# Routing of an image group cut into pieces that run inside the attention of the next group

### Which function is being tuned?

```python
h = tok(x)                                   # 64 images, 169 tokens each, 128 channels
# attention, two softmaxes over 8 heads, their difference, then:
o = o.transpose(0, 2, 1).reshape(b, s, d)
xc = o.transpose(0, 2, 1).reshape(b, G, d // G, s)       # group norm of an image, G = 4
xn = ((xc - mu) * rsqrt(var + EPS)).reshape(b, d, s) * gn_w + gn_b
h = h + (xn.transpose(0, 2, 1) @ out_w.T + out_b)
# mixture of 16 experts, two for each token
xf = layernorm(h).reshape(-1, D)
probs = softmax(xf @ W_gate); top_g, top_i = top_k(probs, 2)
h = h + sum_over_experts(gate_e * (gelu(xf @ W1e) @ W2e))
```

### What does the change do?

The two phases become one function with one loop. An image's iteration on each engine has places (`early`, `middle`, `late`, `first`, `second`) where a piece of the routing of the group before it runs: the first half of a group's routing (norms, projection, residual, transposes) in the eight images behind it, the second half (logits, choice, places) in the next eight, the scatters after that. All of its matmuls write the projections' bank `bx`, between the projections of two images. The loop goes on after the last image without attention (iterations 64 to 91). The order of the attention's own steps in the loops is changed too; the addition of the output bias goes from VectorE to GpSimd; there is one `xn` where there were two; the expert weights are loaded into the space of `xt` once the last group is normalised, and no longer at the start of routing.

```diff
@@ PE loop @@
-            for b in range(-1, B + 2):
-                score(b, 0)
-                weigh(b - 2, 2)
-                weigh(b - 2, HP)
-                score(b, 1)
-                turn(b - 1, (0, 1))
-                queries(b + 1)
-                score(b, 2)
-                keys(b + 1)
-                turn(b - 1, (2, 3))
-                score(b, 3)
-                weigh(b - 1, 0)
-                score(b, 4)
-                turn(b - 1, (4, 5))
-                values(b + 1)
+            def first(b):
+                second_empty(b - 1)
+                if 0 <= b + 2 < B:
+                    pe.wait_ge(s_qe, b + 3)
+                g, i = window(b), b % GB
+                if i == 0:
+                    if window(b, 1) is not None:
+                        logits(window(b, 1), 0)
+                elif g is None:
+                    return
+                elif i == 1:
+                    stats(g)
+                elif i in (3, 4):
+                    project(g, 2 * (i - 3))
+                elif i in (6, 7):
+                    upend(g, 2 * (i - 6))
...
+            for b in range(-2, LAST):
+                turn(b, (0, 1))
+                score(b + 1, 1)
+                queries(b + 2)
+                score(b + 1, 2)
+                first(b)
+                weigh(b, 0)
+                turn(b, (2, 3))
+                keys(b + 2)
+                score(b + 1, 3)
+                score(b + 1, 4)
+                second(b)
+                turn(b, (4, 5))
+                weigh(b, 2)
+                score(b + 2, 0)
+                values(b + 2)
+                weigh(b, HP)
@@ ACT loop @@
+            for b in range(-2, LAST):
                 exps(b, 3)
                 evict(b - 1, (4, 5))
                 exps(b, 4)
                 values(b + 1)
                 exps(b + 1, 0)
+                queries(b + 2)
                 evict(b, (0, 1))
                 exps(b + 1, 1)
                 exps(b + 1, 2)
+                early(b)
+                keys(b + 2)
+                evict(b, (2, 3))
+                late(b)
@@ DVE loop @@
+            def early(b):
+
+                g, past_g, i = window(b), window(b, 1), b % GB
+                if past_g is not None:
+                    if i == 1:
+                        less_top(past_g, 1)
+                    elif i == 2:
+                        gate_which(past_g)
+                    elif i == 3:
+                        place_out(past_g)
+                if g is not None:
+                    if i == 4:
+                        residual(g, 1)
+                    elif i == 5:
+                        residual(g, 3)
+                        token_stat(g, 2)
+                        token_stat(g, 3)
+                    elif i == 6:
+                        token_norm(g, 1)
...
+            for b in range(-2, LAST):
+                early(b)
+                combine(b, 0)
+                reduce(b + 1, 0)
+                invert(b, 1)
+                combine(b, 1)
+                reduce(b + 1, 1)
+                put(b - 1)
+                invert(b, 2)
+                reduce(b + 1, 2)
+                image_stat(b - 1)
+                middle(b)
+                invert(b + 1, 0)
+                reduce(b + 1, 3)
+                combine(b, 2)
+                reduce(b + 1, 4)
+                late(b)
@@ POOL loop @@
+            for b in range(-3, LAST):
+                image_power(b)
+                spread(b + 2)
+                scale_tails(b)
+                widen(b)
+                token_power(b)
+                send(b, slice(0, 1))
+                wrap(b + 2)
+                spread_tails(b + 2)
+                send(b, slice(1, 4))
+                add_bias(b)
                 fetch(b + 3)
```

More of the change, by code:

```diff
@@ L593, in attention_phase @@
         ix = sb("ix", [128, H, HD])
+        gnw = sb("gnw", [128, 2])
+        gmean = sb("gmean", [128, 128])
+        ow = sb("ow", [128, D])
+        ob = sb("ob", [TT, D])
+        gw = sb("gw", [128, E])
+        iota_e = sb("iota_e", [TT, E])
+        region = sb("region", [TT, E])
+        dest = sb("dest", [TT, TPG, K])
+        tile_no = sb("tile_no", [1, MTILES])
+        pre = sb("pre", [TT, 2, TT], BF16)
+        half = sb("half", [128, TPG])
+        pad = sb("pad", [PT, ROW])
+        st = sb("st", [128, GB, 6])
@@ new lines, in attention_routing_phase @@
+        mv = sb("mv", [128, GB, 2])
+        mm = sb("mm", [128, GB])
+        ms = sb("ms", [128, GB, 2])
+        var = sb("var", [128, GB])
+        rstd = sb("rstd", [128, GB])
+        scale = sb("scale", [128, GB])
+        shift = sb("shift", [128, GB])
+        xn = sb("xn", [128, GB, NT])
+        tst = sb("tst", [TT, TPG, 6])
+        tmv = sb("tmv", [TT, TPG, 2])
+        tvar = sb("tvar", [TT, TPG])
+        trstd = sb("trstd", [TT, TPG])
+        rows = [sb(f"rows{u}", [TT, TPG, K, ROW]) for u in range(2)]
@@ new lines, in attention_routing_phase @@
+        x2t = sb("x2t", [128, TPG, TT])
+        logit = sb("logit", [TT, TPG, E])
+        top = sb("top", [TT, TPG])
+        gate = sb("gate", [TT, TPG, E])
+        gsum = sb("gsum", [TT, TPG])
+        best = sb("best", [TT, TPG, 8])
+        which = sb("which", [TT, TPG, 8], U32)
+        whichf = sb("whichf", [TT, TPG, K])
+        hot = sb("hot", [TT, TPG, K, E])
+        hot16 = sb("hot16", [TT, TPG, E], BF16)
+        place = sb("place", [TT, 2, TPG, E])
+        base = sb("base", [TT, TPG + 1, E])
@@ L594, in attention_phase @@
+        slotf = sb("slotf", [TT, TPG, K])
+        slot = [sb(f"slot{u}", [TT, TPG, K], U32) for u in range(2)]
+        cnt = sb("cnt", [1, E], I32)
+        ntile = sb("ntile", [1, E])
+        cum = [sb(f"cum{i}", [1, E]) for i in range(2)]
+        skip = sb("skip", [1, E])
+        tab = sb("tab", [1, MTILES])
+        padrow = sb("padrow", [1, E], I32)
+        past = prob[0:1, :, :, :].rearrange("p a s n -> p (a s n)")[:, 0:MTILES * E].rearrange("p (m e) -> p m e", e=E)
         bx = ps("bx", [128, 512])
+        cy = bx[0:TT, :].rearrange("p (t d) -> p t d", d=D)
@@ L622, in attention_phase, with window @@
         s_o = sem("o")
+        s_init = sem("init")
+        s_hb = sem("hb")
+        s_ist = sem("ist")
+        s_stat, s_statp = sem("stat"), sem("statp")
+        s_ms = sem("ms")
+        s_var, s_rstd = sem("var"), sem("rstd")
+        s_shift = sem("shift")
+        s_xn = sem("xn")
+        s_cy = sem("cy")
+        s_h = sem("h")
+        s_ts = sem("ts")
+        s_tvar, s_trstd = sem("tvar"), sem("trstd")
+        s_x2 = sem("x2")
+        s_id = sem("id")
+        s_x2b = sem("x2b")
+        s_xp, s_xpe = sem("xp"), sem("xpe")
+        s_lg = sem("lg")
+        s_sub = sem("sub")
+        s_exp = sem("exp")
+        s_hot = sem("hot")
+        s_pf, s_place = sem("pf"), sem("place")
+        s_slot = sem("slot")
+        s_step = sem("step")
+        s_sc2 = [sem("sc0"), sem("sc1")]
+        s_pad, s_padw = sem("pad"), sem("padw")
+        s_w = sem("w")
+        XF = 4
+        CHUNKS = [range(4 * k, min(4 * k + 4, TPG)) for k in range(XF)]
+        HALVES = (range(0, 8), range(8, TPG))
+        LAST = GB * (NG + 2) + 12
+        def window(b, back=0):
+            g = b // GB - 1 - back
+            return g if 0 <= g < NG else None
         NS = len(STAGES)
@@ L644, in _ @@
             ins.then_inc(s_zero, 1)
+            pool.memset(half[:, :], -0.5)
+            pool.memset(pad[:, 0:D], 0.0)
+            pool.memset(pad[:, D:ROW].bitcast(U32), NOWHERE)
+            pool.memset(base[:, :, :], 0.0).then_inc(s_init, 1)
+            pool.wait_ge(s_init, 1)
             pool.wait_ge(s_zero, 1)
@@ L708, in scale_tails, with add_bias @@
                                        ALU.mult, ALU.mult).then_inc(s_sc, 1)
-            for b in range(-3, B + 2):
-                widen(b - 1)
-                wrap(b + 1)
+            def add_bias(b):
+                g, k = b // GB, b % GB - 4
+                if not (0 <= g < NG and 0 <= k < XF):
+                    return
+                tiles = hid[:, g * TPG + CHUNKS[k][0]:g * TPG + CHUNKS[k][-1] + 1, :]
+                pool.tensor_tensor(tiles, tiles, ob[:, :].unsqueeze(1).broadcast_to([TT, len(CHUNKS[k]), D]), ALU.add)\
+                    .then_inc(s_hb, 1)
@@ new lines, in image_power, with token_power @@
+            def image_power(b):
+                g = window(b)
+                if g is None or b % GB != 2:
+                    return
+                pool.wait_ge(s_var, g + 1)
+                pool.tensor_tensor(rstd[:, :], var[:, :], half[:, 0:GB], ALU.pow).then_inc(s_rstd, 1)
+            def token_power(b):
+                g = window(b)
+                if g is None or b % GB != 5:
+                    return
+                pool.wait_ge(s_tvar, g + 1)
+                pool.tensor_tensor(trstd[:, :], tvar[:, :], half[0:TT, :], ALU.pow).then_inc(s_trstd, 1)
@@ new lines, in send @@
+            def send(b, part):
+                g, n = divmod(b - 2 * GB - 5, GB)
```

(190 more changed lines are left out.)

466 lines of the change are left out of this document (106 added, 360 removed).

### Where does the old version spend its time?

The page is one execution under the profiler, slowest core; times in us unless marked ns, Lnnn a source line. Parts: engine busy times, 40 slices in busy tenths (PEclk is TensorE's granted clock), DMA queues, the critical chain, the costliest instruction groups (busy, mean ns, idle before and its releaser), DMA issues. The chain is left out here.

```text
span 1785.0 us, 42417 instructions
## 1 busy us (share of the span) xinstructions
PE 1271.1 (71%) x11735; PEld 1093.5 (61%) x11735; DVE 1250.5 (70%) x4433; ACT 1147.2 (64%) x4619; POOL 943.2 (53%) x1466
## 2 busy tenths in 40 slices
PE   4777767999999999999999964343431089999400
PEld 3776756777777777777877753342331078888400
DVE  4998955888888888888888867666766133333167
ACT  3575746999999999999999952111210067766300
POOL 2444424444444444444444422878787657777454
PEclk8999877999999999999999985555555589999755
DMA  4111000000000000000000020111111133333376
GB/s 154 54 42 33 1 1 9 2 2 2 2 2 2 2 2 2 2 3 2 2 2 2 2 78 31 35 38 36 35 36 48 45 86 101 101 93 96 75 176 167
DMA packets 70260, 71.53 MB, mean 40 GB/s; under 512 B 12597, under 2 KB 60810, under 8 KB 69952
## 3 DMA queue, kind: packets, MB, share of 16 engines
q1 hardware_dynamic: 46616, 41.57, 8.6%
q0 software_dynamic: 12544, 22.29, 4.2%
q10 hardware_dynamic: 10920, 5.54, 1.2%
HBM read 40.43 MB, written 29.88 MB: 39 GB/s over the span
## 5 line engine op out<-in xcount | busy, mean ns | idle before, releaser
L892 ACT ACTIVATE a_prob<-a_bs,a_nmax 128x169 f32<-128x169 f32 x1408 | 601.6, 640 | 4.1 <-DVE a_nmax L941 4.1
L892 ACT ACTIVATION_READ_ACCUMULATOR a_prob<-a_bs,a_nmax 128x1 f32 x1408 | 544.6, 446 | 0.0
L941 DVE TENSOR_REDUCE a_nmax<-a_bs 128x2 f32<-128x338 f32 (+1 forms) x640 | 317.4, 537 | 101.4 <-PE a_bs L773 98.8
L973 DVE SCALAR_TENSOR_TENSOR a_att<-a_prob,a_rcp 128x169 f32<-128x169 f32 x704 | 273.7, 446 | 0.5 <-POOL a_prob L707 0.5
L1148 POOL DMA_INDIRECT routed_rows<-r_rows,r_slot x208 | 221.7, 1066 | 72.7 <-issue 71.5
L773 PE MATMUL a_bs<-a_kf,a_qp 32*128 32x169 f32 x2048 | 218.7, 332 | 35.3 <-ACT a_prob L892 33.2
L1563 DVE COPY e_wc<-k_weights 128x512 f32 x184 | 80.2, 436 | 200.2 <-PE e_yp L1513 113.9
L902 ACT ACTIVATE a_flip<-a_bt 128x384 f32<-128x384 f32 x384 | 216.7, 742 | 4.3 <-PE a_bt L785 4.3
L1580 POOL DMA_INDIRECT expert_rows<-e_ys,e_xin x184 | 182.0, 989 | 67.9 <-issue 37.5
L773 PEld LDWEIGHTS a_bs<-a_kf,a_qp 32*128 32x128 f32 x2048 | 152.6, 187 | 85.2 <-ACT a_prob L892 59.1
L317 PE MATMUL t_yp<-t_w,t_norm 128*104 128x128 f32 x1040 | 134.3, 294 | 46.9 <-DVE t_norm L178 46.9
(11 more groups left out here) (192 smaller groups left out, 2890.0 us busy)
## 6 DMA issues: line engine op xcount, KB each, us to landing
e_xin<-routed_rows SPq DMA_DIRECT2D x184, 64.5 KB, 1.9
c_yin<-expert_rows SPq DMA_DIRECT2D x8, 1352.0 KB
t_raw_p<-in_x_dram SPq DMA_DIRECT2D x16, 338.0 KB
out_dram<-c_res ACTq DMA_DIRECT2D x8, 676.0 KB
t_raw_d<-in_x_dram SPq DMA_DIRECT2D x16, 312.0 KB
k_weights<-in_w_dram SPq DMA_DIRECT2D x1, 4096.0 KB, 12.0
routed_rows<-r_rows,r_slot POOLq DMA_INDIRECT x208, 2.4
expert_rows<-e_ys,e_xin POOLq DMA_INDIRECT x184, 2.2
```

Source lines behind the costliest of these rows:

```text
L892: ins = act.activation(prob[:, a, t, :], bank_of(n, u)[:, s * NT:(s + 1) * NT], ACT.Exp, bias=nmax[:, a, t:t + 1], accum_out=rsum[:, a, t: ...
L941: dve.tensor_reduce(nmax[:, a, slots[0]:slots[-1] + 1], bank_of(n, u)[:, 0:m * NT].rearrange("p (s n) -> p s n", n=NT), AX.X, ALU.max, neg ...
L973: ins = dve.scalar_tensor_tensor(out=att[:, t // 2, at:at + NT], in0=scaled, scalar=factor, in1=plain, op0=ALU.mult, op1=ALU.add)
```

### What were the times without the change?

| | |
|---|---|
| time, median of 3 runs (range) | 1787.37 us (1786.75 to 1792.23) |
| the profiled execution: its time, its span | 1786.85 us, 1785.0 us |
| last output of attention put (start) | 1058.0 us |
| first expert tile transposed (start) | 1430.8 us |
| busy share of the span | PE 71%, DVE 70%, ACT 64%, POOL 53% |

### What was predicted before the run?

The prediction took ScalarE to set attention's pace before and VectorE to limit it with routing. It summed 1787 - 373 + 150 + 113 = 1677 us, 8 times in 10 between 1630 and 1735.

### Faster or slower?

New time over old: 1.0048, so close to no change.

The changed kernel takes 1802.66 us (median of 20 runs, 1784.61 to 1811.73) against 1791.66 us (20 runs, 1785.77 to 1797.9) in the same comparison. The ratio, estimated from the fast runs alone and not as that of the two medians, is 1.0048 with a 95% interval of 1.0025 to 1.007: slower, by half a per cent. The profiled execution took 1798.98 us.

What follows compares the result with a forecast made beforehand.

Steps and rivals of the forecast that it cites:

- routing's own phase: Between attention's last output and the first expert tile: the change removes these 373 us.
- a tail of routing behind it: After attention: the last group's chain, 26 scatters (39 us) and 14 us to the first expert tile, about 113 us.
- the 150 us: In attention: slowdown from six groups running both routing halves inside it and one its first half, 6 x 23 + 12.
- VectorE's 107 us of work in eight images: In attention with routing: VectorE's 107 us against ScalarE's 102 makes VectorE the limit; eight images take 116 to 120 us.
- GpSimd's scatters fit: In attention: GpSimd, with 43 us of its own and 40 of scatters, fits.
- The other side: In attention: waits for bank and GpSimd make images with a piece 17.5 us, not 14.5; kernel 1842 us; chance of slower 0.08.

### Why was the prediction wrong?

The prediction was 1677 us, from 1787 - 373 + 150 + 113: the time before, less routing's own phase, plus a slower attention, plus a tail of routing behind it. Measured were 1802.66 us against 1791.66 before, so slower. The term that failed is the 150 us by which attention was to slow down. It rested on VectorE's 107 us of work in eight images becoming the limit, so that eight images would take 116 to 120 us; with both halves of routing they took 131 to 138. Attention slowed by 253.4 us (747.5 to 1000.9 from first to last output), which is all that the overlap gave back (251.1 us between the last output and the first expert tile).

Main cause: routing's pieces stand on VectorE in lumps of up to 5 us. Behind them come late both attention's own steps (the combinations of the two softmaxes) and the reading that empties the PSUM bank which attention's projections and routing share. PE pauses for about 2 us, and after most such pauses its clock is granted at half, 1.2 in place of 2.4 GHz, for 3 to 10 us, in a stage where PE is busy in 90 of 100 us. To price this, the pieces' VectorE time was put as dummy additions into the old program, with the new order of attention's steps and routing still a phase of its own. Spread evenly, attention took 843.7 us. In the lumps of the changed kernel it took 952.1, with the clock down to 0.90. With the same lumps, and PE's pauses filled by idle matmuls (whose output nobody reads), it took 890.5, with the clock at 1.00. The lumps thus cost 108 us there, 62 of them through the clock.

That the real pieces do the same shows in the changed kernel without PE's waits for the shared bank: PE still paused 20 times for more than 1.5 us in forty images (25 with the waits), now 18 times for a late combination, and the clock stayed at 0.90. What the clock costs in the changed kernel itself is not shown: idle matmuls in its own pauses brought the clock from 0.90 to 0.96, but attention only from 1000.9 to 991.9 us, and they added about 95 us of work to PE (395 at 0.24 us, an estimate).

The pieces begin at the ninth image, so the account of the changed kernel is taken from the ninth output of attention to the last (in us, each line the stretch in one trace of one kernel, and what it adds to the line above; the changed kernel's 20 times range over 27 us, so the lines with the half clock are firm only to about that):

| | stretch | adds |
|---|---|---|
| the kernel before | 651.3 | |
| new order of attention's steps alone | 708.9 | 57.6 |
| and VectorE's extra time as dummy additions, spread evenly | 735.5 | 26.6 |
| and in lumps, PE's pauses filled | 776.2 | 40.7 |
| and PE's pauses left (half clock) | 828.9 | 52.7 |
| the changed kernel (also routing's work on PE, ScalarE and GpSimd, and the bank) | 895.8 | 66.9 |

The first eight images add 8.9 us, nearly all through the order (8.5 with the order alone). The lumps with the clock make 93 us of the 253, the new order 66. Of the last 67 us, 17 went when PE no longer waited for the shared bank to be emptied (attention 983.5 in place of 1000.9). For the other 50 the work that routing adds on PE is the likely reason: its matmuls keep PE busy for 64.8 us of the changed kernel's attention. That this work costs that time is argued; no run took it away. That the dummy lumps stand for the real ones in size rests on equal places and times, not on a run that evens out the real pieces.

Point by point:

- That routing's phase ends the kernel for 373 us, and that most of it can be hidden: right. The tail was put at 113 us and measured 121.7.
- That VectorE, with 107 us of work in eight images, sets the pace: wrong. Its work was right (109.5 measured), but eight images took 131 to 138 us from the seventeenth on, with VectorE idle for a fifth of that. The step from a sum of eight images to their time took the average for what counts. Only the old program with the dummy additions spread evenly behaved so: 108 us for eight, VectorE 103 us busy.
- That attention itself goes on as before under a new order of its steps: put at nothing without a reason, and it cost 66 us: the kernel before with this order alone took 1854.22 us, 1.1 us more for each image. The diff showed the loops rewritten on all four engines; the old order had ScalarE at 100 of 100 us and nothing to win.
- That the clock stays at 1.00: taken over from attention before, and not named. PE was busy in 96 of 100 us there, so it was nearly as full as ScalarE; routing's matmuls had been paid in a stage where PE was idle two thirds of the time. In the changed kernel the clock was at 0.50 for 6.8 us behind a pause of 2.44 us. The Trainium skill, "TensorE: Matmul & The Clock Gate", Part 1, gives the two levels and says that they follow how busy the engine has recently been. The Trainium skill, "TensorE: Matmul & The Clock Gate", section "A second HAM failure mode: psum-queue depth-cycling", tells of a kernel in which short, frequent idle times between groups of matmuls made the clock swing between the two. This trace agrees, with 24 half-clock stretches in forty images.
- GpSimd's scatters fit, as forecast: 79 us busy in 138. There is little to spare: when PE's other pauses were filled, four in forty images were waits for GpSimd's copy of the next input, of up to 3.5 us.
- The other side was named: the engines coupled by waits, 17.5 us for an image with a piece. Measured were 16.3 to 17.3 in the groups of eight from the seventeenth image on, so its size was near. Its waits were only in part the right ones: 18 of 25 long pauses in forty images were waits for the bank to be emptied, but attention without these waits was only 17 us shorter, and no pause over 1.5 us was for GpSimd. It was given one chance in twelve, and nothing in the prediction says what a pause of PE costs.

### What carries over to other kernels?

Here PE, VectorE and ScalarE were each over 85% busy in the stage that took the work, and such work has to be cut evenly as well as made to fit in sum. The same 26 us of dummy VectorE additions in eight images (64 of 0.41 us) added 3 us to 104.8 when spread evenly and 17 us in lumps. Before such a move, look for the engine that cannot afford a pause. For PE the pause was paid a second time through the clock, and idle matmuls a little shorter than the pause took part of that back (122.0 to 114.3 us for eight images with dummy lumps). Idle matmuls longer than the pause (3.39 us for 2.44 in the changed kernel) stood in the way. Price a reordering that comes along with an overlap by itself: here it took a quarter of the gain.

### What did the runs show of the hardware?

- Single pauses of PE of 1.4 to 3.2 us, in attention where PE was busy in about 90 of 100 us, were mostly followed by half clock, for 3.4 to 13.7 us at a time. Over forty images (17th output of attention to the 57th) the changed kernel had 25 pauses over 1.5 us and 24 half-clock stretches, 160 of 672 us. Not every long pause was followed by one. Over the same images three kernels had neither: the kernel before with only the new order, the one with dummy additions spread evenly as well, and the one with dummy lumps and filled pauses. Their longest pauses were 0.5, 1.0 and 0.9 us.
- A pause was not the only way to the half clock. Three of the 24 stretches, of 3.4 us each, came without a pause over 0.8 us in the ten microseconds before, two of them right behind routing's logits, 16 matmuls in the trace that are 16 columns wide. At one of them, where the granted clock fell to 0.50 at 1199.4 us, six transposes that had taken 0.87 us just before took 1.48 behind the logits. Why was not tested.

```profile
1193.62 0.87 PE L949 MATMUL a_bt<-k_ident,a_att 128*128 128x128 f32 x6
...
1196.90 1.64 PE L1014 MATMUL a_bx<-a_gw,a_x2t 128*104 128x16 f32 x16
1198.46 0.63 PE L973 MATMUL a_bo<-a_flip,a_va 128*32 128x128 f32 x8
...
1199.24 1.48 PE L949 MATMUL a_bt<-k_ident,a_att 128*128 128x128 f32 x6
```

- Busy time and mean duration of ScalarE depend on how it is fed. The lines give, behind the count, the busy time in us and the mean duration in ns of attention's exponentials and of the reads of their sums, first in the kernel before, where ScalarE was 100% busy, then in the changed one, with the same instructions:

```profile
L892 ACT ACTIVATE a_prob<-a_bs,a_nmax 128x169 f32<-128x169 f32 x1408 | 601.6, 640 | 4.1 <-DVE a_nmax L941 4.1
L892 ACT ACTIVATION_READ_ACCUMULATOR a_prob<-a_bs,a_nmax 128x1 f32 x1408 | 544.6, 446 | 0.0
...
L1158 ACT ACTIVATE a_prob<-a_bs,a_nmax 128x169 f32<-128x169 f32 x1408 | 550.4, 442 | 20.7 <-DVE a_nmax L1260 20.5
...
L1158 ACT ACTIVATION_READ_ACCUMULATOR a_prob<-a_bs,a_nmax 128x1 f32 x1408 | 350.5, 249 | 0.0
```

The means fell by about 200 ns each. In the kernel before, 1408 exponentials of 640 ns sum to 901 us but cover only 601.6, so instructions of a full ScalarE overlap in the trace, and part of the time shown for one is time beside its neighbours.
